# A GNN kernel on one core: target rows in two tables, own scores first, padded key tables in the setup, and layer 2's output rows summed by PE

## The chip, the cores and the metric

The kernel runs on one core of one Trainium2 chip. The metric is the device time of one execution in microseconds. A measurement is the median of several runs; one further execution is profiled, and all rows below come from it. Engines: PE is TensorE, DVE is VectorE, ACT is ScalarE, POOL is GpSimd, SP is SyncE. SP, ACT and POOL also issue DMAs, each into a queue of its own.

## The reference

N = 50,000 nodes with 64 values, E = 25,000 edges with 64 attributes. The edges are sorted by target (`dst`), and the targets are dense at low numbers (50000 times the square of a uniform number).

```python
h = relu(layernorm(x))
agg = segment_sum(edge_attr, src, N)                # by the edge's src
x = x + relu(concat[h, agg, u] @ W1 + b1) @ W2 + b2 # 144 -> 256 -> 64
h = relu(layernorm(x))
src, dst = concat(src, arange(N)), concat(dst, arange(N))   # self loops
h = relu(gat(h, src, dst, gW1, as1, ad1, gb1))
x = x + gat(h, src, dst, gW2, as2, ad2, gb2)

def gat(x, src, dst, W, a_src, a_dst, b):
    h = x @ W
    e = leaky_relu((h @ a_src)[src] + (h @ a_dst)[dst])       # slope 0.2
    w = exp(e - segment_max(e, dst)[dst])
    alpha = w / segment_sum(w, dst)[dst]
    return segment_sum(alpha[:, None] * h[src], dst) + b
```

## The kernel before

The program is a chain of blocks, and behind each there is a barrier of all engines: `order_edges`, `setup`, `sum_edges`, `mlp`, `layers`. Nodes go in 49 chunks of 1024 (`CHUNKS`; the last has 848 nodes on 106 partitions). Edges go in two ways: in 49 groups of 512 (`GROUPS`), and, in the layers, as 128 partitions with 196 consecutive edges each (`EC`; 25,088 places, the last 88 are padding, `E2`).

**order_edges** loads `dst` to see whether it is sorted, copies `dst` and `src` to tables of E entries in DRAM, and sorts only where it has to. ACT zeros the first 6 of 24 pieces of the first `agg` table meanwhile, 544 KB each (L204).

**setup** loads the keys in 18 DMAs of SP (L386 to L414): shifted by one, as tiles, as single keys. Since E is no multiple of 196, each table comes as 127 full partitions and a rest of 108 keys. Then SP loads 22 pieces of weights (L380). ACT zeros the other 18 pieces (L442), PE and ACT fold weights (`ps_u`, `ps_w`, `ps_a`), DVE makes masks and row numbers in a chain, and SP stores `src16` (L434), the source keys as 16 bits.

**sum_edges** sums the attributes of the edges of one source by PE and adds them to the `agg` tables by POOL; beside this it takes the statistics of `x`. Behind the last group a chain of small steps (the tally) finds which chunk each group needs.

**mlp** takes the chunks through LayerNorm, the two products and the second LayerNorm, and ACT stores for each node a row of 132 floats into `tab1`: 64 of h, 2 unused, 64 of x with the MLP added, 2 unused (`HALF` = 66). Behind it POOL gathers, by the row numbers in `dtile`, the rows of the targets of a group, as soon as the chunk that the group needs is stored, and SP stores them to `own_rows` in one DMA (L1051), in runs of 132 floats.

**layers** handles the edges in five parts of 48, 48, 48, 32 and 20 columns (`PARTS`). POOL gathers the source rows of h for each column into F (L1274). SP loads the target rows (`load_own`, L1213, of all 132 floats) into S. In layer 1, DVE computes for a part (`part(0, k)`) the two dots of the own rows with `arow` (L1470, L1472), then those of the gathered rows, then the softmax weights with a scan, and merges F. PE and ACT transform in `units` the nodes and, two parts behind, the merged edges: each unit has a matmul with gW1, relu, a matmul with `bd2`, and a copy by ACT into `lin` (nodes) or back into S (edges), and SP stores it into `tab2` (L1241 for edges, 8 columns each). In layer 2 POOL gathers from `tab2` (L1292), DVE does `part(1, k)`, and at the end POOL scatters the edges' results over the output (L1303). That has to wait until the output rows of all nodes (those that no edge reaches keep them) are stored: `out_rows(later[k])` on DVE adds `lin`, `dx` and the bias in two steps (L1562, L1564), 12 or 13 chunks ahead of each of the first four parts, and ACT issues the stores (L1451). There are two buffers for them (`NO` = 2).

## Time and profile before

| | |
|---|---|
| median of 3 runs | 1851.92 us (1851.89 to 1854.61) |
| profiled execution | 1855.13 us, its span 1853.3 us |
| mean granted clock of TensorE | 0.717 |
| PE busy | 754.4 us (41%) |
| DVE busy | 1035.5 us (56%) |
| ACT busy | 612.9 us (33%) |
| POOL busy | 1105.6 us (60%) |

The span is what the profile covers of an execution. "Busy" counts the instructions of an engine, not its waits. No engine is busy all the time, since the stages follow each other and each has its own limit; so the rows below are read stage by stage. In a row of a timeline the brackets at its end say how long the engine was idle before the instruction and what it waited for.

### The profile page before, as it was taken

The numbers are of one execution on the slowest core, as the hardware profiler recorded it, in microseconds if no ns is written. First come the engines' busy times: TensorE is split into PE (matmuls) and PEld (weight loads), VectorE is DVE, ScalarE is ACT, GpSimd is POOL, SyncE is SP. The second block draws the span as 40 slices with busy tenths as digits, with TensorE's granted clock in tenths as the row PEclk, the third lists the DMA queues.
The fourth block names the chain that finished last, engine by engine and source line by source line (L and its number), as shares of the span: only waits on it lengthen the run. The fifth ranks groups of instructions, "written<-read, shape, count | busy, mean of one in ns | idle before, by whom it ended". The sixth has DMA issues, their size and how long they took to land. (4 is left out here: it accounts for less than half of the span.)

```text
span 1853.3 us, 22333 instructions
## 1 busy us (share of the span) xinstructions
PE 754.4 (41%) x5773; PEld 482.6 (26%) x5773; DVE 1035.5 (56%) x2611; ACT 612.9 (33%) x1780; POOL 1105.6 (60%) x1019
## 2 busy tenths in 40 slices
PE   0044555544278888888544556663000000000000
PEld 0033444434234444443233445552000000000000
DVE  0265676676666666666323898983187794910000
ACT  0044555555356666666333344441000000000000
POOL 1047888888617776323257777502777772577776
PEclk9976665677599999999867778896555555555555
DMA  3796777677458998665277789979527637210000
GB/s 93 301 338 126 154 156 144 148 160 151 102 178 272 278 273 257 215 212 175 98 195 207 209 114 221 204 99 171 158 60 198 174 82 250 85 33 18 17 18 15
DMA packets 302149, 294.57 MB, mean 159 GB/s; under 512 B 186586, under 2 KB 227876, under 8 KB 300412
## 3 DMA queue, kind: packets, MB, share of 16 engines
q1 hardware_dynamic: 207394, 151.78, 31.6%
q10 hardware_dynamic: 41242, 104.35, 16.0%
q0 software_dynamic: 53440, 37.62, 14.2%
q8 instruction: 26, 0.43, 0.1%
q14 instruction: 47, 0.39, 0.1%
HBM read 143.98 MB, written 151.82 MB: 160 GB/s over the span
## 5 line engine op out<-in xcount | busy, mean ns | idle before, releaser
L846 POOL DMA_INDIRECT agg_tables<-tot_agg,idx_agg x196 | 316.7, 1616 | 160.6 <-DVE idx_agg L663 88.3
L1041 POOL DMA_INDIRECT ring_mlp<-node_table,dtile_dense x196 | 198.3, 1012 | 234.0 <-issue 186.9
L1303 POOL DMA_INDIRECT out_dram<-S_layers,rowidx_all x196 | 192.3, 981 | 107.6 <-issue 62.1
L1292 POOL DMA_INDIRECT F_layers<-node_table,idx_layers x196 | 200.2, 1021 | 85.2 <-issue 59.4
L1274 POOL DMA_INDIRECT F_layers<-node_table,src_all x196 | 185.0, 944 | 59.7 <-issue 59.7
L1066 PE MATMUL ps_h_mlp<-hxT_mlp,w_dense 128*128 128x512 f32 x392 | 192.0, 613 | 3.9 <-ACT hid_mlp L935 3.9
L761 PE MATMUL ps_n_agg<-lo_agg,hi_agg 128*128 128x392 bf16 x196 | 66.1, 486 | 221.2 <-DVE lo_agg L706 215.3
L1358 PE MATMUL ps_m_layers<-ident_all,m_layers 128*128 128x128 f32 x4 | 1.2, 388 | 331.8 <-DVE m_layers L1507 331.8
L935 ACT ACTIVATE hid_mlp<-ps_h_mlp,hbias_dense 128x512 f32<-128x512 f32 x196 | 124.8, 682 | 33.8 <-PE ps_h_mlp L1066 28.6
L821 ACT ACTIVATE square_agg<-xs_agg,negmean_dense 128x64 f32<-128x64 f32 x392 | 130.6, 337 | 0.0
L1423 ACT ACTIVATE sc_layers<-sc_layers 128x96 f32<-128x96 f32 (+2 forms) x10 | 2.7, 269 | 371.1 <-DVE sc_layers L1512 371.1
L777 PE MATMUL ps_t_agg<-part_agg,eq_agg 128*128 128x64 bf16 x2352 | 121.3, 231 | 0.0
L1096 PE MATMUL ps_y_mlp<-hid_mlp,w_dense 128*64 128x512 f32 x392 | 96.1, 607 | 48.1 <-ACT hid_mlp L935 48.1
L777 PEld LDWEIGHTS ps_t_agg<-part_agg,eq_agg 128*128 128x128 bf16 x2352 | 115.5, 124 | 0.0
L1578 DVE TENSOR_TENSOR sm_layers<-lead_layers 128x1 f32<-128x1 f32 x1 | 0.2, 159 | 189.3 <-DMA lead_layers<-merged_rows,leadat_all 189.3
L1341 PE MATMUL ps_h_layers<-gT_layers,gw1blk_all 128*128 128x512 f32 (+1 forms) x150 | 89.3, 680 | 40.1 <-ACT hT_layers L1402 39.8
L993 DVE TENSOR_TENSOR row_mlp<-ps_o_mlp,xt_mlp 128x512 f32<-128x512 f32 x49 | 33.9, 693 | 123.3 <-PE ps_o_mlp L1085 118.3
L678 DVE TENSOR_SCALAR eq_agg<-krow_agg,srckey_early 128x512 bf16<-128x512 uint16 x196 | 92.5, 513 | 13.9 <-issue 9.2
L1525 DVE TENSOR_TENSOR_SCAN F_layers<-ps_v_layers,last_layers,F_layers 128x48 f32<-128x48 f32 (+2 forms) x520 | 98.9, 275 | 0.3
L1350 PEld LDWEIGHTS ps_t_layers<-bd_all,hT_layers 128*128 128x128 f32 x590 | 84.9, 206 | 42.9 <-issue 42.1
L1066 PEld LDWEIGHTS ps_h_mlp<-hxT_mlp,w_dense 128*128 128x128 f32 x392 | 67.4, 192 | 91.9 <-issue 53.9
L1362 PE MATMUL ps_m_layers<-ident_all,val_layers 128*128 128x128 f32 x2 | 0.8, 400 | 215.4 <-DVE val_layers L1584 215.4
(267 smaller groups left out, 1883.7 us busy)
## 6 DMA issues: line engine op xcount, KB each, us to landing
agg_tables<-zero_early ACTq DMA_DIRECT2D x48, 544.0 KB, 6.5
node_table<-zero_early SPq DMA_DIRECT2D x48, 528.0 KB
node_table<-row_mlp ACTq DMA_DIRECT2D x48, 528.0 KB, 5.4
ag_mlp<-agg_tables ACTq DMA_DIRECT2D x48, 512.0 KB, 4.4
dh_layers<-node_table SPq DMA_DIRECT2D x96, 256.0 KB, 4.8
own_rows<-ring_mlp SPq DMA_DIRECT2D x49, 264.0 KB, 5.4
node_table<-lin_layers SPq DMA_DIRECT2D x48, 264.0 KB
lin_layers<-node_table SPq DMA_DIRECT2D x48, 264.0 KB, 3.6
```

The source lines that it names most:

```text
L678: nc.vector.tensor_scalar(eq[:, b, j], krow[:, b].rearrange("p (m i) -> p i m", i=GT), con["srckey"][:, bass.ds(g * GT + j, 1)], None, ALU ...
L777: mm = nc.tensor.matmul(ps_t[b][:, i, 0:D], eq[:, b, j, i], part[:, b, v, j], start=(j == 0 and v == 0), stop=(j == GT - 1 and v == 2))
L821: ins = nc.scalar.activation(square[:, b, j], xs[:, b, j], ACT.Square, bias=con["negmean"][:, bass.ds(g * J + j, 1)], accum_out=con["rstd" ...
L846: nc.gpsimd.indirect_dma_start(out=W["sums"], out_offset=bass.IndirectOffsetOnAxis(ap=idx[:, b, i:i + 1], axis=0), in_=tot[:, b, i], in_of ...
L935: nc.scalar.activation(hid[:, r % 2, m, n * 512:n * 512 + 512], ps_h[m][:], ACT.Relu, bias=con["hbias"][:, m:m + 1]).then_inc(hid_out, 1)
L1041: nc.gpsimd.indirect_dma_start(out=ring[:, slot, i, :], out_offset=None, in_=W["tab1"], in_offset=bass.IndirectOffsetOnAxis(ap=con["dtile" ...
L1066: nc.tensor.matmul(ps_h[m][:], con["w1"][:, m * P:m * P + P], hxT[:, r % 2, n * 512:n * 512 + 512], start=True, stop=True).then_inc(hid_do ...
L1096: mm = nc.tensor.matmul(ps_y[D * n:D * n + D, :], con["w2"][:, m, :], hid[:, r % 2, m, n * 512:n * 512 + 512], start=(m == 0), stop=(m == 1))
L1274: nc.gpsimd.indirect_dma_start(out=F[:, c, :], out_offset=None, in_=halves, in_offset=bass.IndirectOffsetOnAxis(ap=con["src2"][:, c:c + 1] ...
L1292: nc.gpsimd.indirect_dma_start(out=F[:, c, :], out_offset=None, in_=W["tab2"], in_offset=bass.IndirectOffsetOnAxis(ap=idx2[:, c:c + 1], ax ...
L1303: nc.gpsimd.indirect_dma_start(out=W["out"], out_offset=bass.IndirectOffsetOnAxis(ap=con["rowidx"][:, c:c + 1], axis=0), in_=S[:, c, 0:D], ...
L1525: ins = nc.vector.tensor_tensor_scan(F[:, cols, f], decay, F[:, cols, f], last[:, f:f + 1] if k else 0.0, ALU.mult, ALU.add)
```

## The change

1. **Padded tables.** `dst_ordered` and `src_ordered` have 25,088 entries, the last 88 filled. `order_edges` loads `src` also as it is, DVE packs it to 16 bits, and SP stores `src16` before it leaves the block; four more zero pieces move there (`EARLY_ZEROS`). `setup` needs 8 edge loads. The fold of the weights moves to the end of `sum_edges`, and so does the wait for the weights.
2. **agg zeros of the second table** are issued behind the squares of a group, not ahead of its copies.
3. **Two tables of target rows.** `own_h` has the 66 floats of h, `own_x` the 64 of x. Layer 1 loads `own_h` alone, into a contiguous S of 66 floats; layer 2 loads `own_x` into X.
4. **Own scores first.** All five parts of the target rows are loaded at the start, and DVE computes their dots before `part(0, 0)`.
5. **Output rows.** PE sums `lin`, `dx` and the bias in three matmuls, ACT copies the sum and issues its store. The chunks are dealt 14, 14, 12, 9.

```diff
-EARLY_ZEROS = 6
+EARLY_ZEROS = 10
+EDGE_LOADS = 8
...
@@ order_edges, SP
+            sp.dma_start(srcr[0:FULLP, :], W["src"][0:FULLP * EC].rearrange("(p c) -> p c", c=EC)).then_inc(raw_in, 16)
...
+            sp.wait_ge(src_packed, 1)
+            sp.dma_start(W["src16"].rearrange("(p c) -> p c", p=P), src_h[:]).then_inc(src16_saved, 16)
...
+            sp.wait_ge(src16_saved, 16)
@@ order_edges, DVE
+            dve.wait_ge(raw_in, 16 * 2)
+            nc.vector.tensor_copy(src_h[:], srcr[:]).then_inc(src_packed, 1)
@@ setup, SP
-            sp.dma_start(di[0:FULLP, 1:EC + 1], W["dst_ordered"][0:FULLP * EC].rearrange("(p c) -> p c", c=EC)).then_inc(edge_loaded, 16)
...
+            sp.dma_start(di[:, 1:EC + 1], dst_rows).then_inc(edge_loaded, 16)
...
@@ mlp, SP
-                sp.dma_start(W["own_rows"][g * GE:g * GE + GE, :].rearrange("(i p) f -> p i f", p=P),
-                             ring[:, slot]).then_inc(ring_saved[slot], 16)
+                for name, a, b in (("own_h", 0, ROW), ("own_x", HALF, HALF + D)):
+                    sp.dma_start(W[name][g * GE:g * GE + GE, :].rearrange("(i p) f -> p i f", p=P),
+                                 ring[:, slot, :, a:b]).then_inc(ring_saved[slot], 16)
@@ layers, SP
-            own_at = {("node", sum(shares_of[:k]) - 8): k for k in range(1, NP)}
+            for k in range(1, NP):
+                load_own(k)
...
-                    sp.dma_start(edge_rows[:, cols, :], S[:, cols, 0:ROW]).then_inc(edge_saved, 16)
+                    sp.dma_start(edge_rows[:, cols, :], S[:, cols, :]).then_inc(edge_saved, 16)
...
             for k in range(NP):
+                cols = slice(STARTS[k], STARTS[k + 1])
+                sp.dma_start(X[:, cols, :], rest_view[:, cols, :]).then_inc(own_rest_in[k], 16)
                 for i in later[k]:
                     reload(i)
@@ layers, PE
+            for i in range(CHUNKS):
+                b = i % NB
+                pe.wait_ge(lin_in[b], 16 * (i // NB + 1))
+                pe.wait_ge(rest_in[b], 16 * (i // NB + 1))
+                wait(pe, out_added, i - 1)
+                bank = ps_n[i % 2][:].rearrange("p a n -> p (a n)")
+                nc.tensor.matmul(bank, con["ident"][:], lin[:, b, :, 0:D], start=True, stop=False)
+                nc.tensor.matmul(bank, con["ident"][:], dx[:, b], start=False, stop=False)
+                nc.tensor.matmul(bank, one_row[:], con["gb2row"][0:1].unsqueeze(1).to_broadcast([1, J, D]),
+                                 start=False, stop=True).then_inc(rest_added, 1)
@@ layers, ACT
                 for i in later[k]:
+                    act.wait_ge(rest_added, i + 1)
+                    wait(act, out_saved[i % NO], 16 * (i // NO))
+                    nc.scalar.copy(oout[:, i % NO].rearrange("p j c -> p (j c)"),
+                                   ps_n[i % 2][:].rearrange("p a n -> p (a n)")).then_inc(out_added, 1)
@@ layers, DVE
             for k in range(NP):
+                own_scores(k)
+            for k in range(NP):
                 part(0, k)
...
-                out_rows(later[k])
                 part(1, k)
```

The instruction order shows the three places. First SP's queue at the start of `setup`, before (`di`, `srcg`, `dstg`, `srcr` and `dtile` are tiles of keys):

```order
L386 DMA srcc_setup<-in_src_dram 128x48x4
L387 DMA srcc_setup<-in_src_dram 106x4
L389 DMA di_setup<-dst_ordered 127x196
L390 DMA di_setup<-dst_ordered 1x108
L393 DMA di_setup<-dst_ordered 127x1
L394 DMA di_setup<-dst_ordered 126x1
L396 DMA di_setup<-dst_ordered 1x1
L399 DMA srcg_setup<-src_ordered 127x196
L401 DMA srcg_setup<-src_ordered 1x108
L399 DMA dstg_all<-dst_ordered 127x196
L401 DMA dstg_all<-dst_ordered 1x108
L403 DMA srcr_setup<-in_src_dram 127x196
```

and after:

```order
L382 DMA srcc_setup<-src 128x49x4
L384 DMA di_setup<-dst_ordered 128x196
L386 DMA di_setup<-dst_ordered 127x1
L387 DMA di_setup<-dst_ordered 127x1
L388 DMA srcg_setup<-src_ordered 128x196
L389 DMA dtile_setup<-dst_ordered 128x128
L390 DMA dtile_setup<-dst_ordered 68x128
L391 DMA last_key_setup<-dst_ordered 1x49x1
```

Twelve rows have become eight: the loads of 127 partitions and their rests of 1x108 are now single loads of 128 partitions, `dstg` and `srcr` have gone, and two loads of single keys remain.

Second DVE in layer 1, ahead of the first part, where `S_layers` holds the target rows and `F_layers` the gathered rows. Before, the own scores of part 0 end and its gathered rows follow:

```order
L1470 TENSOR_TENSOR prod_layers<-S_layers,ps_v_layers 128x1536
L1472 TENSOR_REDUCE sc_layers<-prod_layers 128x24
L1489 TENSOR_TENSOR sc_layers<-sc_layers 128x48
L1491 CAST idx_layers<-F_layers 128x48
L1470 TENSOR_TENSOR prod_layers<-F_layers,ps_v_layers 128x1536
L1472 TENSOR_REDUCE sc_layers<-prod_layers 128x24
L1470 TENSOR_TENSOR prod_layers<-F_layers,ps_v_layers 128x1536
L1472 TENSOR_REDUCE sc_layers<-prod_layers 128x24
```

After, the last rows of the own scores of part 4 stand at that place:

```order
L1466 TENSOR_TENSOR prod_layers<-S_layers,ps_v_layers 128x1280
L1468 TENSOR_REDUCE self_score_layers<-prod_layers 128x20
L1475 TENSOR_TENSOR self_score_layers<-self_score_layers,ade_layers 128x20
L1490 CAST idx_layers<-F_layers 128x48
L1466 TENSOR_TENSOR prod_layers<-F_layers,ps_v_layers 128x1536
```

The cast of the gathered rows' numbers now has the products and reductions of all five parts ahead of it.

Third ACT in layer 2. Before, stores of output rows (made by DVE) stand in blocks of 12 and 13 between the exponentials of two parts:

```order
L1423 ACTIVATE sc_layers<-sc_layers 128x96
L1425 ACTIVATE sc_layers<-sc_layers 128x96
L1451 DMA out_dram<-oout_layers 128x512 x12
L1423 ACTIVATE sc_layers<-sc_layers 128x96
L1425 ACTIVATE sc_layers<-sc_layers 128x96
L1451 DMA out_dram<-oout_layers 128x512 x12
L1423 ACTIVATE sc_layers<-sc_layers 128x96
```

After, a piece around the first exponentials:

```order
L1443 COPY oout_layers<-ps_n_layers 128x512
L1447 DMA out_dram<-oout_layers 128x512
L1443 COPY oout_layers<-ps_n_layers 128x512
L1447 DMA out_dram<-oout_layers 128x512
L1415 ACTIVATE sc_layers<-sc_layers 128x96
L1417 ACTIVATE sc_layers<-sc_layers 128x96
L1443 COPY oout_layers<-ps_n_layers 128x512
L1447 DMA out_dram<-oout_layers 128x512
```

Each store now has a copy from PSUM ahead of it, and the exponentials of the parts stand between the blocks of rows as before.

## Rows read from the trace of the kernel before

**Rows 1.** Stages: window, its length, PE, PEld, DVE, ACT, POOL busy, clock, DMA, GB/s

```profile
0.00:79.00 79.00, 4.61 (x18) 3.78 (x18) 12.45 (x46) 2.41 (x7) 9.13 (x34) 1.00 0.53 187
79.00:508.00 429.00, 193.53 (x3042) 156.70 (x3042) 276.68 (x908) 213.92 (x1031) 316.66 (x196) 0.66 0.72 168
508.00:943.00 435.00, 342.49 (x1372) 163.81 (x1372) 265.87 (x445) 255.70 (x490) 198.29 (x196) 0.95 0.68 211
943.00:1282.00 339.00, 211.78 (x1336) 157.12 (x1336) 236.28 (x580) 137.53 (x239) 187.07 (x199) 0.80 0.88 179
1282.00:1587.00 305.00, 0.00 (x0) 0.00 (x0) 199.36 (x484) 2.21 (x8) 200.18 (x196) 0.50 0.58 162
1587.00:1853.00 266.00, 1.96 (x5) 1.19 (x5) 44.90 (x149) 1.15 (x5) 194.24 (x198) 0.50 0.08 24
```

**Rows 2.** Timeline of the setup: start, length, engine, line, instruction

```profile
17.16 0.20 POOL L346 MEMSET ones_early<- 128x128 f32 x1 [14.31 <-remote]
...
45.02 0.36 SPq L380 DMA_DIRECT2D w_dense<-in_L_gnn_W_dram  x1
...
48.26 21.91 ACTq L442 DMA_DIRECT2D agg_tables<-zero_early  x18
...
67.49 1.32 SPq L434 DMA_DIRECT2D src<-src_h_setup  x1
...
75.93 0.36 DVE L540 CAST dtile_dense<-ps_d_setup 128x196 int32<-128x196 f32 x1 [17.49 <-PE ps_d_setup L462]
```

**Rows 3.** A stretch of the setup, columns as in the stages

```profile
26.00:28.00 2.00, 0.00 (x0) 0.00 (x0) 0.00 (x0) 0.00 (x0) 0.00 (x0) 1.00 0.06 18
```

**Rows 4.** DMA queues, 55 to 67 us: packets, MB, share of 16 engines

```profile
q10 hardware_dynamic: 1258, 4.86, 98.4%
q1 hardware_dynamic: 707, 0.10, 5.1%
```

**Rows 5.** DMA queues, 560 to 740 us

```profile
q10 hardware_dynamic: 12873, 30.50, 52.6%
q0 software_dynamic: 4162, 8.79, 19.4%
q1 hardware_dynamic: 17334, 8.88, 16.8%
```

**Rows 6.** DMA queue of SyncE, 1199 to 1211 us

```profile
q1 hardware_dynamic: 4038, 1.44, 118.4%
```

**Rows 7.** Timeline of the MLP, DVE's row sum in two steps running

```profile
801.19 0.69 DVE L993 TENSOR_TENSOR row_mlp<-ps_o_mlp,xt_mlp 128x512 f32<-128x512 f32 x1 [2.35 <-PE ps_o_mlp L1085]
...
809.04 0.69 DVE L993 TENSOR_TENSOR row_mlp<-ps_o_mlp,xt_mlp 128x512 f32<-128x512 f32 x1 [2.35 <-PE ps_o_mlp L1085]
```

**Rows 8.** DVE in layer 1: groups by line, then its timeline

```profile
L1472 DVE TENSOR_REDUCE sc_layers<-prod_layers 128x24 f32<-128x1536 f32 x21 | 36.8, 1753 | 0.7
...
L1470 DVE TENSOR_TENSOR prod_layers<-S_layers,ps_v_layers 128x1536 f32<-128x1536 f32 x14 | 24.5, 1752 | 16.6 <-DMA S_layers<-own_rows 16.3
...
1006.38 0.20 DVE L1491 CAST idx_layers<-F_layers 128x48 int32<-128x48 f32 x1 [31.47 <-DMA F_layers<-node_table,src_all]
...
1232.79 0.19 DVE L1518 TENSOR_TENSOR ps_v_layers<-sc_layers,same_all 128x20 f32<-128x20 f32 x1 [7.42 <-ACT sc_layers L1423]
...
1252.14 0.28 DVE L1572 TENSOR_TENSOR val_layers<-ps_m_layers,joins_all 128x128 f32<-128x128 f32 x1
```

**Rows 9.** ACT in layer 1, groups by line

```profile
L1417 ACT COPY lin_layers<-ps_t_layers 128x528 f32<-128x528 f32 x49 | 29.4, 599 | 84.9 <-DMA node_table<-lin_layers 71.5 <-PE ps_t_layers L1350 13.4
```

**Rows 10.** POOL from layer 1 to the end, groups by line

```profile
L1292 POOL DMA_INDIRECT F_layers<-node_table,idx_layers x196 | 200.2, 1021 | 85.2 <-issue 59.4 <-DMA node_table<-lead_layers 25.8
L1303 POOL DMA_INDIRECT out_dram<-S_layers,rowidx_all x196 | 192.3, 981 | 107.6 <-issue 62.1 <-DMA out_dram<-oout_layers 45.5
```

**Rows 11.** DVE in layer 2, groups by line

```profile
L1562 DVE TENSOR_TENSOR oout_layers<-lin_layers,dh_layers 128x512 f32<-128x512 f32 x49 | 33.9, 692 | 77.5 <-DMA out_dram<-oout_layers 63.3 <-DMA dh_layers<-node_table 14.1
```

**Rows 12.** PE at the start of layer 1, timeline

```profile
948.58 1.92 PE L1341 MATMUL ps_h_layers<-gT_layers,gw1blk_all 128*128 128x512 f32 x2
```

More of the change, by code:

```diff
@@ L780, in _ @@
             groups(pe, body)
+            pe.wait_ge(con["loaded"], 16 * 22)
+            for m in range(2):
+                nc.tensor.matmul(ps_w[:, 2 * P + m:2 * P + m + 1], w1u[:, m * P:m * P + P], u0[:, :], start=True, stop=True)
+            for l in range(2):
+                mm = nc.tensor.transpose(ps_w[0:D, l * P:l * P + P], wst[:, l, :], con["ident"][:])
+            mm.then_inc(folded, 1)
+            pe.wait_ge(folded_out, 1)
+            for k in range(2):
+                nc.tensor.matmul(ps_a[:, k * D:k * D + D], av[:, 0, k:k + 1].to_broadcast([D, P]), wT[:, 0, 0:D],
+                                 start=True, stop=True)
+            nc.tensor.matmul(ps_a[:, 2 * D:2 * D + 2], wT[:, 1, :], av[:, 1, :], start=True, stop=True).then_inc(folded, 1)
             pe.wait_ge(tally_out, 1)
@@ L1151, in layers @@
         own_in = [sem(f"own_in{k}") for k in range(NP)]
+        own_rest_in = [sem(f"own_rest_in{k}") for k in range(NP)]
         merged_saved, stored = sem("merged_saved"), sem("stored")
@@ L1197, in layers @@
         merged_view = W["merged_rows"].rearrange("(p c) f -> p c f", p=P)
-        own_view = W["own_rows"].rearrange("(p c) f -> p c f", p=P)
+        own_view = W["own_h"].rearrange("(p c) f -> p c f", p=P)
+        rest_view = W["own_x"].rearrange("(p c) f -> p c f", p=P)
         edge_units = sum(len(e) for e in edges)
-        share2 = CHUNKS // (NP - 1)
-        later = [list(range(k * share2, CHUNKS if k == NP - 2 else (k + 1) * share2)) for k in range(NP - 1)] + [[]]
+        ends2 = (0, 14, 28, 40, CHUNKS, CHUNKS)
+        later = [list(range(ends2[k], ends2[k + 1])) for k in range(NP)]
         @block.sync
@@ L1464, in link, with dots @@
                     dve.wait_ge(dve_step, count[0])
-            def dots(i, rows, which, k):
+            def dots(out, rows, which, k):
                 for a, b in pieces[k]:
```

218 lines of the change are left out of this document (87 added, 131 removed).

## The prediction

> **What bounds the kernel now.** I first read the table of stages [rows 1]. The program is a chain of blocks with barriers between them, so each stage has a bound of its own, and the share of busy time over the whole span says little. The reader is to see six stages in it: ordering and setup (to 79 us), the edge sums (429 us), the MLP (435 us), layer 1 (339 us), the gathers of layer 2 (305 us) and the scatters (266 us). The setup keeps no engine busy for more than 12.5 of 79 us. In the MLP PE has 342 us of 435 at nearly full clock; in layer 1 DVE has 236 us of 339 and the DMA engines 0.88; in layer 2 POOL has 200 of 305 and PE nothing.
>
> Then the timeline of the setup [rows 2]. The block begins at 17.2, its 18 edge loads are issued until the first weight load at 45.0, ScalarE, which waits for all of them, starts its zeros at 48.3, the 22 weight loads are issued until 67.5, and then the store of the packed keys follows. One DVE step near the end waits 17.5 us for PE, which is behind the fold of the weights. In [rows 3] I read what the long edge loads do: while one of 127 partitions is under way, the 16 DMA engines together show a share of 0.06, that is one engine of sixteen, and 18 GB/s; 127x196 keys of 4 bytes (99.6 KB) take 5.5 us by that.
>
> For the DMA price of small pieces I compared three stretches [rows 4 to 6]. For layers 1 and 2 I read what DVE, ACT and POOL wait for [rows 8 to 10].
>
> **The change, part by part.**
>
> *Ordering.* It gains a raw load of the source keys (127 partitions), a DVE cast, and the store of the packed keys, which SP waits for. The new load lies on the one engine that also serves the load of the destination keys: 5.5 us, then its own 5.5 us, from about 7.5. From about 10 us on, ten zero stores of 544 KB share the engines (before: six). Beside them, [rows 4] shows, 707 small SP packets came through in 12 us on 16 engines, 12*16/707 = 0.27 us for each, against 5.5/127 = 0.043 us alone. The ten zeros take about 13.4 us (4.86 MB in 12 us), in which 49 rows pass; the rest follows quickly, until about 24.4. Cast and store bring the end to about 26.5 where it is 17.2 now: **+9.4**. Bounds: +3 if the row load is through before the zeros start, +12 if every row meets them.
>
> *Setup.* 18 loads become 8, and of five long ones of 127 partitions there is none left (two loads of one key for each of 127 partitions stay). By [rows 2] the 18 took 27.9 us from the block's start to the first weight load. I take about 9 for the 8 (first wait, and 0.4 to 1.3 us for each as in these rows), then the same 22.4 us of weight loads (45.02 to the src16 store at 67.49), and nothing behind them, since the packed store has moved and the block no longer waits for the weights. The stage ends at 26.5 + 9 + 22.4 = 57.9, some 58.5 with the barrier, against 79: **-20** including the +9.4 above. DVE's own chain (12.45 us busy in all) lies beside the weight loads, since its 17.5 us wait was for the fold [rows 2]. ACT has 14 zeros to issue at 21.91/18 = 1.2 us, 17 us, from about 12 us after the start: also hidden. If the loads still took 1.3 us each with stalls, -17; if the ordering costs only +3, -27.
>
> *Edge sums.* The agg[1] zeros of the first four groups move behind the squares on ACT: the first groups get their sums a little earlier, -1.5. The fold (8 small PE and ACT steps) is now ahead of the tally matmuls: +1.4. Together **0**, within 3 either way. Cover: its operands landed 400 us before.
>
> *MLP.* SP's one store for each of 49 groups (512 runs of 528 bytes) becomes two (512 of 264 and 512 of 256 bytes). In [rows 5], 17,334 SP packets, nearly all of them own-row stores (33 groups of 512), took 16.8% of 180 us on 16 engines: 27.9 ns each, 0.9 us of DMA for a group. What does a packet of 264 bytes cost? In [rows 6] there are only such packets, 4038 in 12 us: 12*16/4038 = 47.5 ns each (or 57 by their own share of 118%, which overlaps). So a run of half the size costs 1.7 times as much, a group 1024*47.5/16 = 3.0 us. [...]
> Who would wait? The own gathers are behind the MLP only through DMA time. An MLP step is 7.85 us [rows 7]; in the stretch of [rows 5] with 23 steps and 33 groups, the DMA engines give a step 0.526*180/23 = 4.1 us, a group's gathers 0.194*180/33 = 1.06 us, and the store 0.9. With the new store the whole stage needs about 47.5*4.1 + 49*1.06 + 49*3.0 = 394 us in the some 373 us from the first gather's start to the end of the last chunk, if shares don't overlap: +21. If they overlap as in [rows 6] by 1.18, the first two terms shrink to 209 and the sum to 356: 0. I take the middle: **+10**. At 57 ns and without overlap it is 194 + 52 + 49*3.65 = 425, that is +52.
>
> *Layer 1.* Three edits. (a) The own scores of all five parts are done first. Their price: 14 products and 14 reductions of 24 columns at 1.75 us [rows 8] are 49 us, the shorter pieces bring them to about 60. They start at about 960 as before and would end at 1020; part 0 needs its gathers, which landed at 1006.4 after a wait of 31.5 us [rows 8]. So part 0 begins some 10 to 14 us later, but parts 1 and 2 then no longer hold own scores (14.5 us each) between the gather landings that they wait for, so this delay is gone by part 2. Parts 3 and 4 come after the last gathers and lose their own scores, 10.2 + 6.2 = 16.4 us by the same piece prices. (b) Edge rows of S become contiguous: a store of 8 columns has 128 runs of 2112 bytes instead of 1024 of 264. [rows 6] shows that 4038 of the old packets fill 12 us, 25 stores some 75 us of the DMA engines' 0.88 busy share; the new ones take at most 128 times the 0.27 us of a long one, /16 = 2.2 us each. ACT waits 71.5 us in the layer for node table stores [rows 9], and DVE 7.4 us for ACT in the last part [rows 8]: that wait goes, the others shrink. So DVE's last merge comes at 1252.1 - 16.4 - 6.3 = 1229.4, **-22.7**. (c) What follows it, merged rows, their lead gather and the lead store (POOL's 25.8 us wait for the lead's row [rows 10]), runs beside fewer packets: **-5.6** of it. Sum **-28**. Bounds: -35 if the ACT waits also shorten parts 1 and 2; -15 if the gathers, which now meet all own loads (6.6 MB, some 16 us of DMA at the rate of [rows 4]) at the start, push the last part by that.
>
> *Layer 2.* Now POOL's gathers end at 1282 + 196*1.325 = 1542 (200.2 busy and 59.4 between them [rows 10]), and the scatters start only at 1587.4, after 45.5 us of waiting for the last output row store [rows 10]. Its rows come from DVE, in blocks of 12 or 13 ahead of each part: 49 pairs of 0.69 us and 77.5 us of waiting [rows 11], before a part whose gathers are long in. The change takes them off DVE: PE sums a row in three matmuls, ACT copies and issues. A cold f32 matmul of 512 columns is 1.92 us [rows 12], at the clock of 0.50 that PE has in layer 2 [rows 1], that is 1.2 GHz; 3*1.92 = 5.8 us for a row, about 3 at full clock; the two output buffers set about the present 2.9 us (67.5 + 77.5 us over 49 rows) as the other limit. ACT does 14, 14, 12 and 9 rows ahead of weights 0 to 3. Weights 2 are due when part 2's gathers are in, about 191 us into the layer, plus DVE's first steps; the 9 rows behind them take 26 to 52 us and the last store 15: done at 232 to 258 us after the layer's start, where the gathers end at 260. So POOL's whole wait goes: **-45**. The cover is 2 us thin at the cold end.
>
> Sum: -20 + 0 + 10 - 28 - 45 = **-83**. The profiled execution has a span of 1853.3 and a time of 1855.1; less 83 they are 1770 and 1772. The median of the runs, 1851.9, less 83 gives 1769; I say **1768**.
>
> **Rivals.**
> (1) *The MLP becomes bound by DMA.* Speaks for it: 0.526 + 0.194 + 0.168 = 0.89 of the DMA time is used already [rows 5]. Against it: half the target rows belong to the first quarter of the nodes, so the late groups leave room. It gives +35 to +52 in that stage instead of +10: 1793 to 1810. Chance 0.17.
> (2) *The output rows stay late*, PE cold, ACT held behind weights(1,k) by DVE's part: then the scatters wait still, some 38 of the 45 us stay: 1806. For it: the 2 us of cover; against it: PE works steadily through layer 2 and rows of the MLP show a clock of 0.95. Chance 0.08.
> (3) *All upper bounds together in setup and layer 1* (-27, -35) with an MLP that costs nothing: 1852 - 27 - 35 - 45 = 1745 to 1755. Chance 0.18.
> (4) *Slower than before.* One mechanism: the MLP's stage grows by more than the 93 us that the others give. From 4.1 us of DMA for a step and 1.06 for the gathers, the stage of 49 steps has to take 373 + 93 us; (466 - 194 - 52)/49 = 4.5 us for a group's store, 70 ns for a packet of half size. [rows 6] says 47.5 to 57. At 80 ns it would be 5.1 us a group, and the kernel 1852 - 93 + 124 = 1883. Chance 0.04.
> My forecast itself (1755 to 1785) has 0.5; 0.03 is left for gains that are lost again elsewhere, so that no change shows.
>
> **How the numbers follow.** What a measurement of this kernel can tell from no change is about 0.2%, 4 us. All cases but (4) and the last are faster: 0.93; no change 0.02; slower 0.05. The range takes in case (3)'s better half and most of case (1): 1742 to 1806.
>
> **What the profile after would show.** The first block ends near 26, the edge loads land about 12 us into the setup, and the first load of the edge sums is issued near 58. In the MLP two own stores a group, SP packets of 256 bytes near 50 ns, and own gathers that lag at most a few chunks, with the stage at 440 to 450 us. In layer 1 DVE starts with 60 us of own scores, part 4's first product follows part 3 directly, and the edge stores' landings are short. In layer 2 POOL passes from its last gather to the first scatter with less than 5 us of wait. Wrong would be: an MLP stage over 460 us, an idle time of POOL ahead of the scatters over 10 us, or an ordering stage that eats what the setup gives (over 35 us).

## The result, and the profile after

The changed kernel takes 1753.15 us (1752.69 to 1757.46, 4 runs) where the kernel before took 1853.06 us beside it: a ratio of 0.9466, 95% interval 0.9448 to 0.9483, that is 99.9 us less (forecast: 84 less, range 1742 to 1806). Its profiled execution has a span of 1750.9 us and a mean clock of 0.755.

The stages after, from the same view as [rows 1] (window, length, busy time of PE, PE's weight loads, DVE, ACT and POOL, granted clock, DMA share, GB/s):

```profile
0.00:56.00 56.00, 1.65 (x6) 1.32 (x6) 12.70 (x47) 0.00 (x0) 8.51 (x31) 1.00 0.75 260
56.00:485.00 429.00, 201.74 (x3054) 163.38 (x3054) 278.71 (x908) 216.68 (x1038) 314.77 (x196) 0.63 0.73 168
485.00:920.00 435.00, 343.54 (x1372) 164.59 (x1372) 265.89 (x445) 255.37 (x490) 198.67 (x197) 0.94 0.73 210
920.00:1233.00 313.00, 204.35 (x1336) 152.19 (x1336) 236.57 (x580) 136.94 (x239) 187.13 (x201) 0.81 0.60 170
1233.00:1484.00 251.00, 166.30 (x294) 53.40 (x294) 135.70 (x401) 30.54 (x57) 191.56 (x196) 0.79 0.79 226
1484.00:1751.00 267.00, 1.96 (x5) 1.18 (x5) 41.78 (x134) 1.15 (x5) 194.94 (x198) 0.50 0.08 24
```

The ends of stages can be read from the first instruction behind each barrier, and in layer 2 from POOL's first gather and first scatter. So one gets this table (us); the forecast's terms stand beside it:

| stage | before | after | difference | forecast |
|---|---|---|---|---|
| ordering | 17.16 | 20.89 | +3.7 | +9.4 |
| setup | 61.86 | 35.38 | -26.5 | -29.4 |
| edge sums | 429.19 | 429.17 | 0 | 0 |
| MLP and own rows | 434.73 | 434.20 | -0.5 | +10 |
| layer 1 | 339.41 | 313.33 | -26.1 | -28 |
| layer 2, gathers | 305.09 | 251.32 | -53.8 | -45 |
| layer 2, scatters | 265.86 | 266.61 | +0.8 | 0 |
| span | 1853.3 | 1750.9 | -102.4 | -83 |

**The first two stages**, timeline of the profile after, the rows that answer to [rows 2]:

```profile
8.67 11.61 ACTq L213 DMA_DIRECT2D agg_tables<-zero_early  x10
12.90 0.26 DVE L234 CAST src_h_order<-srcr_order 128x196 uint16<-128x196 int32 x1 [2.35 <-DMA srcr_order<-in_src_dram]
13.19 0.37 SPq L189 DMA_DIRECT2D src<-src_h_order  x1
...
20.89 0.20 POOL L347 MEMSET ones_early<- 128x128 f32 x1 [17.85 <-remote]
...
33.65 15.68 ACTq L416 DMA_DIRECT2D agg_tables<-zero_early  x14
...
54.02 1.24 SPq L377 DMA_DIRECT2D gb1col_all<-in_L_gnn_b_dram  x2
56.27 0.35 SPq L573 DMA_DIRECT2D krow_agg<-src  x1
```

The raw keys were in and were cast at 12.9. The packed store, issued at 13.2, landed 5.5 us later, at 18.7. ScalarE issues its ten zero stores one behind the other until 20.3 (8.67 + 11.61), and the next block begins at 20.9. So the block ends with ScalarE's issues, not with the packed store. The edge loads are in at 33.65, 12.8 us into the setup; DVE's chain has no wait for the fold left; the last weight load is issued at 55.3, and one us later the next stage begins.

**The MLP**, DMA queues over 180 us at the same distance from its start as in [rows 5] (packets, MB, share of 16 engines; below, KB each and us to landing):

```profile
q10 hardware_dynamic: 12857, 30.43, 54.0%
q1 hardware_dynamic: 35060, 8.84, 23.3%
...
own_h<-ring_mlp SPq DMA_DIRECT2D x33, 132.0 KB, 5.4
own_x<-ring_mlp SPq DMA_DIRECT2D x33, 128.0 KB, 6.2
```

(The price of a packet is here the time that it takes up on one of the 16 engines.) SP has 35,060 packets where it had 17,334, and 23.3% of the engines' time where it had 16.8%: 0.233*180*16/35060 = 19.1 ns for a packet of 256 or 264 bytes. A group's store costs 1.22 us of DMA, not 3.0.

**Layer 1**, ACT's node rows (answer to [rows 9]), then DVE's casts at the head of parts 0 and 1, and two waits of DVE:

```profile
L1409 ACT COPY lin_layers<-ps_t_layers 128x528 f32<-128x528 f32 x49 | 29.3, 598 | 33.2 <-DMA node_table<-lin_layers 22.7 <-PE ps_t_layers L1331 10.1 <-issue 0.4
...
L1415 ACT ACTIVATE sc_layers<-sc_layers 128x96 f32<-128x96 f32 (+2 forms) x5 | 1.3, 269 | 76.5 <-DVE sc_layers L1511 76.5
```

```profile
993.08 0.20 DVE L1490 CAST idx_layers<-F_layers 128x48 int32<-128x48 f32 x1
1043.00 0.21 DVE L1490 CAST idx_layers<-F_layers 128x48 int32<-128x48 f32 x1 [12.38 <-DMA F_layers<-node_table,src_all]
...
1188.74 0.19 DVE L1517 TENSOR_TENSOR ps_v_layers<-sc_layers,same_all 128x20 f32<-128x20 f32 x1 [6.58 <-ACT sc_layers L1415]
...
1223.73 0.29 DVE L1572 TENSOR_TENSOR val_layers<-val_layers,joins_all 128x128 f32<-128x128 f32 x1 [9.13 <-ACT val_layers L1421]
```

ACT's wait for DVE's scores in the kernel before, the same group:

```profile
L1423 ACT ACTIVATE sc_layers<-sc_layers 128x96 f32<-128x96 f32 (+2 forms) x5 | 1.3, 269 | 40.9 <-DVE sc_layers L1512 40.9
```

The own scores end 73.4 us into the layer, so part 0 begins 10 us later than before (63.4). Part 1 begins 123.4 us into the layer, as before (123.3): there DVE waits for the gathers, so the delay is gone. The DMA engines' share in the layer fell from 0.88 to 0.60, and ACT's wait for node table stores from 71.5 to 22.7 us. But DVE still waits 6.6 us for ACT's exponentials in the last part (7.4 before), and its wait for ACT in the join of the leads grew from 1.8 to 9.1 us.

**Layer 2**, POOL (answer to [rows 10]), PE's matmuls of the output rows, and ACT's last row:

```profile
L1284 POOL DMA_INDIRECT out_dram<-S_layers,rowidx_all x196 | 193.0, 985 | 62.4 <-issue 62.4
L1273 POOL DMA_INDIRECT F_layers<-node_table,idx_layers x196 | 191.6, 977 | 80.0 <-issue 59.4 <-DMA node_table<-lead_layers 20.6
```

```profile
L1372 PE MATMUL ps_n_layers<-lin_layers,ident_all 128*128 128x512 f32 x98 | 64.3, 743 | 60.1 <-ACT oout_layers L1443 27.9 <-issue 22.7 <-DMA dh_layers<-node_table 9.4
L1374 PE MATMUL ps_n_layers<-gb2row_all,one_row_layers 1*128 1x512 f32 x98 | 58.2, 675 | 0.0
```

```profile
1457.48 0.58 ACT L1443 COPY oout_layers<-ps_n_layers 128x512 f32<-128x512 f32 x1 [13.88 <-PE ps_n_layers L1374]
1458.10 0.27 ACTq L1447 DMA_DIRECT2D out_dram<-oout_layers  x1
```

The first scatter has no wait for output stores left, and the gathers' mean fell from 1021 to 977 ns. PE's matmul of 512 columns comes as two records of 0.68 to 0.74 us: about 1.4 us a matmul, between the 1.92 of [rows 12] and full clock, at a granted clock of 0.79. The last row is issued at 1458, 26 us before POOL's first scatter, which has only the 0.3 us of idle time that every gather has.

### The profile page after: what moved, and what is told of

Its sections match the earlier page's. It is cut to its first block and busy times, and to the rows that moved or that the text cites. A ratio compares the mean times of both kernels' runs of the same rounds, so it can differ in the third digit from the quotient of the medians.

```text
span 1750.9 us, 22971 instructions
## 1 busy us (share of the span) xinstructions
PE 919.5 (53%) x6067; PEld 536.1 (31%) x6067; DVE 971.3 (55%) x2514; ACT 640.7 (37%) x1829; POOL 1095.6 (63%) x1017
## 5 line engine op out<-in xcount | busy, mean ns | idle before, releaser
L1273 POOL DMA_INDIRECT F_layers<-node_table,idx_layers x196 | 191.6, 977 | 80.0 <-issue 59.4
L727 PE MATMUL ps_t_agg<-part_agg,eq_agg 128*128 128x64 bf16 x2352 | 126.8, 236 | 0.0
L727 PEld LDWEIGHTS ps_t_agg<-part_agg,eq_agg 128*128 128x128 bf16 x2352 | 120.6, 127 | 0.0
L711 PEld LDWEIGHTS ps_n_agg<-lo_agg,hi_agg 128*128 128x128 bf16 x196 | 20.1, 125 | 254.8 <-DVE lo_agg L656 208.4
L1372 PE MATMUL ps_n_layers<-lin_layers,ident_all 128*128 128x512 f32 x98 | 64.3, 743 | 60.1 <-ACT oout_layers L1443 27.9
```

The lines of the kernel that those rows point to most:

```text
L727: mm = nc.tensor.matmul(ps_t[b][:, i, 0:D], eq[:, b, j, i], part[:, b, v, j], start=(j == 0 and v == 0), stop=(j == GT - 1 and v == 2))
L1273: nc.gpsimd.indirect_dma_start(out=F[:, c, :], out_offset=None, in_=W["tab2"], in_offset=bass.IndirectOffsetOnAxis(ap=idx2[:, c:c + 1], ax ...
```

## The experiments

Each ran on one chip beside the kernel before, whose median moved from chip to chip (1849.0, 1843.2 and 1850.2 us for the three sets below). So ratios to it are compared, and the stages of the profiled executions:

| run | median us | ratio (95%) | ordering + setup | sums | MLP | layer 1 | gathers | scatters |
|---|---|---|---|---|---|---|---|---|
| before | 1851.9 | | 79.0 | 429.2 | 434.7 | 339.4 | 305.1 | 265.9 |
| before_edges_apart | 1839.0 | 0.9939 (0.9920 to 0.9958) | 79.4 | 429.6 | 433.3 | 326.8 | 306.3 | 266.1 |
| before_split4 | 1911.2 | 1.0342 (1.0317 to 1.0366) | 79.5 | 426.8 | 495.7 | 333.4 | 305.7 | 266.6 |
| before_rows_by_pe | 1796.2 | 0.9703 (0.9680 to 0.9726) | 79.3 | 429.6 | 433.7 | 334.6 | 251.9 | 265.9 |
| before_own_first | 1836.2 | 0.9972 (0.9957 to 0.9987) | 78.4 | 427.6 | 433.5 | 321.5 | 306.4 | 266.5 |
| after | 1753.2 | 0.9466 (0.9448 to 0.9483) | 56.3 | 429.2 | 434.2 | 313.3 | 251.3 | 266.6 |
| after_again | 1751.9 | 0.9462 (0.9442 to 0.9483) | 55.7 | 429.6 | 434.9 | 313.8 | 252.5 | 266.6 |
| after_adjacent | 1752.8 | 0.9479 (0.9441 to 0.9517) | 56.0 | 431.5 | 436.0 | 312.2 | 252.1 | 265.9 |
| after_own_by_part | 1759.6 | 0.9545 (0.9509 to 0.9581) | 55.6 | 426.6 | 434.1 | 325.3 | 251.0 | 266.7 |
| after_2_early_zeros | 1752.3 | 0.9506 (0.9469 to 0.9544) | 54.3 | 431.4 | 432.1 | 313.5 | 251.1 | 266.7 |
| after_node_shares | 1746.0 | 0.9464 (0.9432 to 0.9496) | 55.8 | 430.3 | 433.5 | 307.0 | 251.2 | 266.5 |
| after_x_by_psum | 1743.2 | 0.9415 (0.9393 to 0.9436) | 55.8 | 433.5 | 432.7 | 312.7 | 245.1 | 264.4 |
| after_weights_late | 1742.1 | 0.9420 (0.9398 to 0.9442) | 50.1 | 435.0 | 434.8 | 307.1 | 252.1 | 266.4 |
| after_best | 1733.6 | 0.9372 (0.9353 to 0.9391) | 47.1 | 434.2 | 432.8 | 306.8 | 245.2 | 264.2 |

Where nothing of it is edited, a stage moves from run to run too: the setup, the gathers and the scatters by under 2 us, the MLP by 3, the edge sums by 7, layer 1 by up to 6 in the kernels with the old edge stores and by under 2 in the changed ones. Differences below that are not read as effects.

### Why did the smaller pieces cost the MLP nothing?

**before_edges_apart** scatters the pieces of the stores of [rows 6] over the table. The prediction took its price for small pieces from these.

```diff
-        edge_rows = W["tab2"][N:N + E2, :].rearrange("(p c) f -> p c f", p=P)
+        edge_rows = W["tab2"][N:N + E2, :].rearrange("(c p) f -> p c f", p=P)
```

> The kernel before, but the 8x66 pieces of a partition in layer 1's edge stores go to places 128 rows (33 KB) apart in the second node table, not next to each other; layer 2 then gathers misplaced edge rows. Theory N: the price of a 264 byte piece falls from 57 ns of share (47.5 of wall time) to 20 to 30, ACT waits less than half of its 71.5 us for node table stores, layer 1 gets 5 to 25 us shorter. Theory Q: price, waits and time stay, 1853 us within 4.

The SP queue in the same window as [rows 6], with the landing of the edge stores, and ACT's node rows:

```profile
q1 hardware_dynamic: 4798, 1.24, 75.3%
...
node_table<-S_layers SPq DMA_DIRECT2D x4, 264.0 KB, 5.6
```

```profile
L1417 ACT COPY lin_layers<-ps_t_layers 128x528 f32<-128x528 f32 x49 | 29.4, 599 | 61.1 <-DMA node_table<-lin_layers 47.9 <-PE ps_t_layers L1350 13.3
```

And the landing in the kernel before, same window:

```profile
node_table<-S_layers SPq DMA_DIRECT2D x4, 264.0 KB, 10.1
```

Same size, same number of pieces, same strided source in SBUF, other addresses: the store lands in 5.6 us, not 10.1, and a packet of the queue (some node rows are among them) takes 0.753*12*16/4798 = 30 ns of share, not 1.184*12*16/4038 = 56. ACT's wait for stores falls from 71.5 to 47.9 us, layer 1 to 326.8 us, which is 7 to 13 less than in the kernels whose layer 1 isn't edited, and the kernel's time by 0.6%. So the 47.5 ns were not the price of 264 bytes as such: about half of it came from where the pieces lie. That it is the neighbour written just before, as theory N says, fits, but the edit also changes how far apart the partitions' pieces are, and no run separates the two. Of theory N's numbers only the "less than half" of ACT's wait was too bold.

**after_adjacent** does the reverse in the MLP.

```diff
-                    sp.dma_start(W[name][g * GE:g * GE + GE, :].rearrange("(i p) f -> p i f", p=P),
+                    sp.dma_start(W[name][g * GE:g * GE + GE, :].rearrange("(p i) f -> p i f", p=P),
```

> The changed kernel, but each own store of 264 or 256 byte pieces puts the four pieces of a partition next to each other in DRAM (rows 4p to 4p+3) where the change puts them 128 rows (33 KB) apart; the rows land in another order, so the later layers work on misplaced own rows. Number and size of the pieces are the same. Theory N (neighbours cost): small pieces that follow each other in DRAM hinder each other, so the price in the MLP rises from 19 ns (23.3% of 180 us on 16 engines for 35060 packets) to 40 to 60 ns, the MLP stage from 434 us by 0 to 40 us. Theory Q (the 47.5 ns of the layer 1 stores were another thing, for instance their queue or strided source): the price stays at 19 ns within 3, the stage and the whole kernel at 434 and 1753 us within 4.

```profile
q1 hardware_dynamic: 34814, 8.78, 28.2%
...
own_h<-ring_mlp SPq DMA_DIRECT2D x33, 132.0 KB, 6.1
own_x<-ring_mlp SPq DMA_DIRECT2D x33, 128.0 KB, 8.0
```

A packet takes 0.282*180*16/34814 = 23.3 ns (19.1 before the edit), the landings grow by 0.7 and 1.8 us (those of ACT's node rows too, from 6.6 to 8.6), the stage by 1.8 us, within its noise. The result lies between the theories: pieces laid out as neighbours cost more here too, but by a fifth, not by a factor of two. In the layer there are eight of them in a row and no other queue is active in the window; here four, among other queues' packets. Which of these makes the difference was not tried.

**before_split4** asks how near the stage is to its DMA limit.

```diff
-                sp.dma_start(W["own_rows"][g * GE:g * GE + GE, :].rearrange("(i p) f -> p i f", p=P),
-                             ring[:, slot]).then_inc(ring_saved[slot], 16)
+                for a in range(0, WIDE, 33):
+                    sp.dma_start(W["own_rows"][g * GE:g * GE + GE, a:a + 33].rearrange("(i p) f -> p i f", p=P),
+                                 ring[:, slot, :, a:a + 33]).then_inc(ring_saved[slot], 16)
```

The waits on `ring_saved` count 64 for a group accordingly.

> The kernel before with each own store as four DMAs of 33 floats of each row (512 pieces of 132 bytes each), that is 2048 packets a group where it had 512 and the change has 1024. If a small far-apart piece costs about 19 ns whatever its size, a group takes 2048*19/16 = 2.4 us of DMA (0.9 before), the MLP stage has room for it, and the time is 1853 to 1857 us. If the forecast's reason holds that the stage is at the edge of its DMA time (0.89 busy), it grows by 20 us or more. If the price falls with size to under 14 ns, nothing at all changes.

```profile
q10 hardware_dynamic: 10700, 25.34, 55.6%
q1 hardware_dynamic: 43704, 5.60, 37.3%
q0 software_dynamic: 3317, 6.99, 20.5%
...
own_rows<-ring_mlp SPq DMA_DIRECT2D x87, 66.0 KB, 11.9
```

```profile
L993 DVE TENSOR_TENSOR row_mlp<-ps_o_mlp,xt_mlp 128x512 f32<-128x512 f32 x49 | 33.9, 692 | 183.4 <-DMA node_table<-row_mlp 97.1 <-PE ps_o_mlp L1086 86.3
```

The price did not stay at 19 ns: 0.373*180*16/43704 = 24.6 ns for 132 bytes, 3.15 us a group, about what the forecast had assumed for the change (3.0). And the stage grew by 61 us, so the first branch of the expectation (room enough) missed and the second (20 us or more) came. The queues have 0.556 + 0.205 + 0.373 = 1.13 of shares, and DVE, which writes the rows of the MLP, waits 97 us for their stores. So rival 1 of the prediction describes a real limit. This run reaches it with twice as many packets, of half the size, as the change would have; at 3 us a group the change may well have lost more than the forecast's 10 us, but no run has exactly that. The formula of the prediction gives 195 + 52 + 49*3.15 = 401 us against 373, +28: it misses that the MLP's own stores get late, too. With 1.22 us it gives 307, and the change is clear of the limit.

### Layer 2

**before_rows_by_pe** has the edit of the output rows alone: PE's three matmuls and ACT's copy as in the diff of the change, and

```diff
-                out_rows(later[k])
                 part(1, k)
```

> The kernel before with only the edit of the output rows in layer 2 (PE sums, ACT copies and stores, 14/14/12/9). If this edit alone makes the 53.8 us of layer 2: 1796 to 1802 us, layer 2 from 305 to about 251 us, and the POOL gathers' mean falls from 1021 to about 977 ns. If layer 2 needs the X table and narrow S too: less than 48 us saved, over 1805 us.

The stage falls from 305.1 to 251.9 us: the edit alone is worth 53.2 of the 53.8 us, and the POOL gathers' mean falls to 980 ns. The forecast of 45.5 us counted POOL's wait only. Where do the other 8.6 us of POOL's busy time come from? The timeline of the kernel before shows it, with DVE and POOL side by side:

```profile
1448.77 0.94 POOL L1292 DMA_INDIRECT F_layers<-node_table,idx_layers  x1 [0.30 <-issue]
1449.05 3.36 DVE L1551 TENSOR_TENSOR S_layers<-F_layers,S_layers 128x3072 f32<-128x3072 f32 x1
1450.02 3.21 POOL L1292 DMA_INDIRECT F_layers<-node_table,idx_layers  x1 [0.30 <-issue]
1452.45 3.35 DVE L1552 TENSOR_TENSOR S_layers<-S_layers,ps_v_layers 128x3072 f32<-128x3072 f32 x1
1453.53 0.94 POOL L1292 DMA_INDIRECT F_layers<-node_table,idx_layers  x1 [0.30 <-issue]
...
1455.72 0.68 DVE L1562 TENSOR_TENSOR oout_layers<-lin_layers,dh_layers 128x512 f32<-128x512 f32 x1
1456.03 1.19 POOL L1292 DMA_INDIRECT F_layers<-node_table,idx_layers  x1 [0.30 <-issue]
```

Gathers take 0.94 us. The one that starts under L1551, a DVE add of F and S, both in SBUF, lasts 3.21 us: it ends 0.8 us behind the add. The one that starts under L1562 (`lin` + `dx`, both in SBUF) lasts 1.19 and also ends 0.8 us behind DVE. Under L1552, of which one input lies in PSUM, POOL isn't held, nor is the gather that had started before L1551. Over the whole stage of the kernel before, 27 gathers start under an L1562 and last 1.21 us in mean, together 7.1 us over 0.945 each; three start under an L1551, together 8.0 us over. The edit takes the first lot away, which is most of the 8.6 us; the second stays in the changed kernel (three gathers, 6.6 us over, under its L1551). The Trainium skill, GPSIMD Engine Reference, section 1 (Specifications), says that POOL shares its SBUF interface with VectorE and contends with DVE instructions with two SBUF inputs. The trace agrees.

**after_x_by_psum** takes the last large instruction of this kind away.

```diff
-                    link(nc.vector.tensor_tensor(S[:, cols, 0:D], F[:, cols, 0:D], X[:, cols, :], ALU.add))
+                    for a in range(c0, c1, UNIT):
+                        b = min(a + UNIT, c1)
+                        link(nc.vector.tensor_copy(ps_p[:, 0:b - a, :], X[:, a:b, :]))
+                        link(nc.vector.tensor_tensor(S[:, a:b, 0:D], F[:, a:b, 0:D], ps_p[:, 0:b - a, :], ALU.add))
```

> The changed kernel, but in layer 2 DVE adds X in pieces of 8 columns that it first copies into a PSUM bank, so that no DVE instruction of the add has both inputs and its output in SBUF. In the trace of before, POOL's gathers last 0.94 us beside every DVE instruction with a PSUM operand, and 3.21 us or 1.2 to 1.4 us where they start beside one with three SBUF operands (lines L1551 and L1562). If such DVE instructions hold up POOL's descriptor writing: the slow gathers of layer 2 go (mean from 977 to 950 ns), 4 to 6 us less in that stage, 0.25 to 0.35% faster than the changed kernel. DVE has 5 us more of work in each part but waits 5 to 22 us there. If the long gathers are due to something else (DMA traffic), nothing changes.

```profile
L1273 POOL DMA_INDIRECT F_layers<-node_table,idx_layers x196 | 185.4, 946 | 80.2 <-issue 59.5 <-DMA node_table<-lead_layers 20.8
```

The mean is 946 ns, and no gather lasts over 1 us. The gathers' stage is 7.3 us shorter than in after_again, the scatters' 2.2, and the ratio is 0.9415 against 0.9462. More work on DVE made the kernel 0.5% faster, somewhat more than the expected 0.25 to 0.35%. The mechanism is shown by this run.

**after_again** is the changed kernel without an edit, as a base for this set.

> The changed kernel once more, on this chip, as the base of the other three: 0.9466 of the time of before within 0.3%, with the stages 20.9, 35.4, 429, 434, 313, 251 and 267 us.

It came as expected.

### Layer 1

**before_own_first** has the own scores of all parts first, with all loads at the start, and nothing else of the change.

```diff
-            load_own(0)
-            own_at = {("node", sum(shares_of[:k]) - 8): k for k in range(1, NP)}
+            for k in range(NP):
+                load_own(k)
...
             for k in range(NP):
+                own_scores(k)
+            for k in range(NP):
                 part(0, k)
```

> The kernel before with only the own scores of all five parts first in layer 1 (all loads of own_rows, 132 floats wide, at the start), the edge stores still in 264 byte pieces. The changed kernel's layer 1 is 26 us shorter. If DVE's order alone does it, 1823 to 1830 us (layer 1 shorter by 20 to 26). If it needs the contiguous edge stores as well (ACT keeps its 71.5 us of waits and its weights come late to parts 3 and 4), only 5 to 15 us. If the 13 MB of own rows at the start delay the first gathers, less again or slower than before.

It is 0.28% faster, 5 us. Its layer 1 takes 321.5 us, where kernels with this stage unedited have 333 to 339: less 12 to 18. That is not the 20 to 26 of the first theory but about the 5 to 15 of the second (the contiguous stores are needed as well), and the overall ratio shows less than the stage does. DVE's wait for ACT in the last part is 12.2 us (7.4 in [rows 8]), so part of the 16.4 us of own scores became a wait:

```profile
1217.85 0.19 DVE L1520 TENSOR_TENSOR ps_v_layers<-sc_layers,same_all 128x20 f32<-128x20 f32 x1 [12.16 <-ACT sc_layers L1422]
```

**after_own_by_part** puts them back into the parts of the changed kernel.

```diff
             for k in range(NP):
                 own_scores(k)
-            for k in range(NP):
                 part(0, k)
```

> The changed kernel with each part's own scores ahead of that part again; the loads are still all at the start and S is contiguous. If DVE's order is worth the 16.4 us of the forecast: 1767 to 1771 us. If the contiguous stores are the larger part: under 1760. Layer 1 grows by the same amount, the other stages stay.

Layer 1 grows by 12.0 us (325.3 against 313.3), and the ratio by 0.8%. So DVE's order is worth 12 of the 26 us, given the other edits. The other 14 belong together to the contiguous edge stores, the narrower target rows and the loads at the start; no run has the contiguous stores alone, though before_edges_apart shows that cheaper edge stores by themselves are worth 7 to 13. DVE's wait for ACT in the last part takes back a part of what the order gives: it is 2.9 us here, 6.6 in the changed kernel and 12.2 in before_own_first. **after_node_shares** tests whether ACT's backlog makes this wait:

```diff
-        shares_of = (16, 10, 8, 8, 7)
+        shares_of = (20, 14, 9, 4, 2)
```

> The changed kernel with layer 1's node units dealt 20, 14, 9, 4, 2 ahead of the weights of parts 0 to 4 (16, 10, 8, 8, 7). ScalarE now waits 25.6, 23.7 and 24.2 us for DVE's scores of the first three parts and DVE then 6.6 us for ScalarE in the last. If ScalarE's backlog is that last wait: the wait falls under 1 us and the kernel is 5 to 8 us faster, 1745 to 1748. If node units are bound by loads and stores early on, part 0 or 1 gets late instead and the time is the same or some us more.

```profile
1182.34 0.18 DVE L1517 TENSOR_TENSOR ps_v_layers<-sc_layers,same_all 128x20 f32<-128x20 f32 x1
```

DVE no longer waits there (the row has no idle time), and layer 1 is 6.3 us shorter. In the whole time the ratio of this set (0.9464) can't be told from that of the change in another; the same edit inside after_weights_late shows 307.1 us again.

### The first two stages

**after_2_early_zeros:**

```diff
-EARLY_ZEROS = 10
+EARLY_ZEROS = 2
```

> The changed kernel with 2 zero stores in the ordering stage and 22 in the setup (10 and 14 in the change). Forecast's reason (small DMAs of SP crawl beside the zeros): the ordering stage ends at 14 to 16 us, not 20.9, since the src16 store lands in 2 us and not 7; but ScalarE then issues 22*1.12 = 25 us of zeros behind the edge loads, so the setup ends at 53 to 58 where it ends at 56.3, and the sum is 0 to -4 us. If the zeros are not what slows the first stage, it ends at 20 to 21 and the kernel gets 3 to 9 us slower.

```profile
8.50 1.11 ACTq L213 DMA_DIRECT2D agg_tables<-zero_early  x2
13.01 0.37 SPq L189 DMA_DIRECT2D src<-src_h_order  x1
```

It ends the ordering stage at 16.75 us, not 20.9. ScalarE has issued its two zeros at 9.6, and the block now ends with the packed store, which lands 3.2 us after its issue, at 16.2. Beside ten zeros the same store takes 5.5 us and lands at 18.7, but ScalarE's issues go on until 20.3. So more zeros do slow the store, by 2.3 us, and yet what sets the end in the changed kernel is the time that ScalarE takes to issue them, 1.16 us each. The keys were cast at 12.7, against 12.9: the eight zeros more hardly touched their load. The first weight load is issued 8.8 us into the setup, not 11.4, since the load of `di` takes 3.3 us to issue and not 5.8; in the changed kernel the last of the early zeros land only at 26.8. But ScalarE now issues 22 zeros until 53.5, and the setup grows from 35.4 to 37.5. The sum is 2 us less, and the edge sums give it back in this run; the total is no different that can be told.

**after_weights_late** moves the 22 weight loads from `setup` to behind the last group of the edge sums on SP, and has the shares above.

```diff
@@ setup, SP
-            load(con["w1"][:], W["W1"][0:P, :])
...
@@ sum_edges, SP
             groups(sp, body)
+            load(con["w1"][:], W["W1"][0:P, :])
...
```

> The changed kernel with the 22 weight loads of SP moved from the setup to behind the last group of the edge sums, and the node units dealt 20, 14, 9, 4, 2. The setup's end is then set by ScalarE's zeros, whose issue ended at 49.3 us, not by SP's loads (55.3): setup shorter by 5 to 6 us; the loads land in 3 us behind the last group, beside PE's work, so the edge sums gain nothing and lose 0 to 2. Layer 1 shorter by 6 as in the run with these shares alone. Together 8 to 12 us, 0.5 to 0.65% faster than the changed kernel. If the zeros' late landing then holds the first scatter, the edge sums lose what the setup gains.

The setup takes 29.2 us, not 35.1, layer 1 307.1. The edge sums take 435.0, 5 more than after_again; but in after_x_by_psum, where they are not touched, they took 433.5. Whether the zeros that land late cost something there stays open. The ratio is 0.9420.

**after_best** joins these edits with X by PSUM, and deals the setup's 14 zeros to ACT and SP.

```diff
+            sp.wait_ge(edge_loaded, 16 * EDGE_LOADS)
+            for k in range(EARLY_ZEROS + 1, ZERO_DMAS, 2):
+                sp.dma_start(flat(W["agg"][0], k * P * ZERO_ROWS, ZERO_ROWS, D), con["zero"][:]).then_inc(table_zeroed, 16)
@@ setup, ACT
-            for k in range(EARLY_ZEROS, ZERO_DMAS):
+            for k in range(EARLY_ZEROS, ZERO_DMAS, 2):
```

> The changed kernel with weights late, the node shares, X by PSUM, and the 14 zeros of the setup dealt to ScalarE's and SP's queues, 7 each. If the queue's depth is what holds ScalarE at its issues, the setup ends with DVE's chain at 46 to 47 us, 2 to 3 us earlier than with ScalarE alone; if the DMA engines' rate holds it, the same as there. In all 12 to 19 us less than the changed kernel, 1732 to 1741 us on a chip where that takes 1753.

```profile
33.41 6.82 SPq L395 DMA_DIRECT2D agg_tables<-zero_early  x7
33.41 6.99 ACTq L401 DMA_DIRECT2D agg_tables<-zero_early  x7
```

Seven issues on either queue take 7 us, where 14 on ACT took 15.7. The setup ends at 47.05, 0.9 us behind DVE's last step, so DVE's chain is what bounds it now. 1733.6 us, 0.9372 (0.9353 to 0.9391), is the fastest version, 0.95% below the changed kernel in the same set.

## Why the prediction was right, and where its sizes were off

The time came out 15 us below the forecast of 1768. The large gains (setup, layer 1, layer 2) came by the mechanisms that were forecast, which the runs show; how near the total came is in part luck, since errors of both signs went into it. The MLP (10.5 us), the ordering (5.7) and layer 2 (8.8) came out better, the setup (2.9), layer 1 (1.9) and the scatters (0.8) worse. 1753 lies outside the 1755 to 1785 that the prediction called its forecast itself, in the band of its case (3), of which only the MLP that costs nothing came true, not the upper bounds of setup and layer 1.

**Ordering, +9.4 forecast, +3.7 measured.** The mechanism failed here, and the number near the lower bound (+3) is chance. The prediction let 49 rows of the raw keys pass beside the zeros at 0.27 us each. They were cast at 12.9, just when rows at 0.043 us from 7.5 on would be in, so the price beside the zeros was wrong. What the block then waited for was a path that the prediction left out: ScalarE's ten issues, until 20.3. Its own 1.2 us for an issue, which it used for the setup, would have given this end.

**Setup, -20 with the ordering, -22.8 measured.** The edge loads landed 12.8 us in ("about 12"), the weight loads took 23.0 us (22.4), nothing was behind them. The setup alone was 3 us longer than forecast, the ordering 5.7 shorter. The 3 us are the edge loads: the first weight load was issued 11.4 us into the block, not 9, since the early zeros were still landing; with two early zeros it was 8.8.

**Edge sums, 0 and 0.** As forecast, but the two terms of 1.5 us in it are below what the stage moves from run to run, so they are not tested.

**MLP, +10 forecast, -0.5 measured.** The step that failed is "a run of half the size costs 1.7 times as much": the price was taken from the one stretch of the trace with only such packets, and these lay next to each other in DRAM. before_edges_apart shows that the addresses made about half of it, and the measured price is 19.1 ns, below the 27.9 of a full row; why it is below the 30 ns of before_edges_apart too stays open. The Trainium skill, DMA: Bandwidth & Descriptors, section Specifications, says that transfers below 512 bytes fall off line rate by a read-modify-write. The trace agrees that they are off it: by the byte the small pieces cost 19.1/260 = 0.073 ns against 27.9/528 = 0.053. But half the size at 0.7 of the price makes a group 1.4 times dearer, not 3.4 times as forecast; the read-modify-write itself is shown by no run here. That the stage is near its limit was right, as before_split4 shows.

**Layer 1, -28 forecast, -26.1 measured.** The delay of part 0 and its end by part 2 came as forecast. The sum held, one part of it not: "that wait goes" (7.4 us of DVE for ACT). It was 6.6 us still, although ACT's waits for stores fell by 49 us; its waits for DVE's scores grew from 40.9 to 76.5 us instead, so that ACT's units piled up late. after_node_shares removes the wait by dealing fewer units late. What follows DVE's last merge was 5.3 us shorter (5.6), though with a wait of 9.1 us for ACT in it that hadn't been foreseen.

**Layer 2, -45 forecast, -53.8 measured.** POOL's wait of 45.5 us went whole, as forecast, with the last row issued 225 us into the layer. The cover that was thought 2 us thin is wider, since PE didn't stay at its cold price. Missing was a term: POOL's gathers themselves got 8.6 us shorter, since DVE's adds of two SBUF tiles (L1562) had held them. The large one that is left in the changed kernel was worth 7 us more.

## What to carry to other kernels

An engine that issues many large stores ahead of a barrier holds the barrier by its issues alone: count them as a path of their own. A price for a small DMA piece belongs to its addresses too, not to its size alone: take it from a row whose pieces lie in DRAM as those of the edit will. Beside a POOL that paces a stage with gathers, give DVE adds one operand in PSUM, or move them to PE and ACT, even if DVE isn't busy. When one engine's waits are removed, look in its in-order queue for where it stands next; here ACT's next wait was for DVE, and the split of its units had to follow.

## What the runs showed of the hardware that was not expected

- 264 byte pieces, eight neighbours in a row, one queue: 56 ns of share each and 10.1 us to landing; the same 33 KB apart: 30 ns and 5.6 us. What in the addresses does it is not shown. In the MLP: 19.1 ns apart and 23.3 with four neighbours; 132 byte pieces 24.6 ns.
- A POOL gather that starts under a DVE add of two SBUF tiles ends 0.8 us behind that add (3.21 us long under one of 3.36 us, 1.21 us in mean under 27 of 0.68); with one operand in PSUM it keeps its 0.94 us.
- Zero stores of 544 KB on ScalarE's queue take ScalarE 11.6 us to issue for ten, 15.7 for 14 and 26.7 for 22, some 1.2 us each; 14 on two queues, 7 on each, take 7 us.
- A load of 127 partitions of keys was hardly slowed by the zeros of the other queue: its cast began at 12.9 us with ten zeros, at 12.7 with two.
